# The second tile of scores of batch 0 on the other 64 rows of the array

### Which function is being tuned?

```python
# x: (4, 256, 256), ctx: (4, 256, 64)
Q, K = ctx @ Wq.T, ctx @ Wk.T                      # 4 heads
sim = einsum('bhnd,bhmd->bnm', Q, K) / (sqrt(16) * 4)   # scores, (4, 256, 256)
threshold = top_k(sim, 76)[0][:, :, -1:]
A = sigmoid(sim) * (sim >= threshold)
A = (A + A.swapaxes(-1, -2)) * 0.5
g = sigmoid(gamma_raw)
x = x + (1 - g) * layernorm(x) + g * A
z = layernorm(x)
# top 2 of 8 experts, each gelu(z @ fc1 + b1) @ fc2 + b2, 256 x 256 x 256
out = x + sum over experts of weight * expert(z)
```

### Which lines change?

The context of batch 0 is loaded a second time into partitions 64 to 127, by a DMA that ScalarE issues ahead of its table load. Tile 1 of M @ ctx is written to partitions 64 to 127 of its PSUM bank and copied to the same partitions; tile 1's scores multiply these two, on the other 64 rows of the array. On VectorE the copy of tile 1's scores moves from behind the moments, gathers and variances of x to between the first and the second moment.

```diff
+        ctx_up = sb("ctx_up", [P, N])[D:]
+        u_up = sb("u_up", [P, P])[D:]
...
             def u_of_tile(t):
-                nc.tensor.matmul(U_BANKS[t][0:D, 0:P], m_sb[:], ctx_sb[:, t * P:(t + 1) * P], start=True,
+                rows = slice(t * D, (t + 1) * D)
+                nc.tensor.matmul(U_BANKS[t][rows, 0:P], m_sb[:], ctx_sb[:, t * P:(t + 1) * P], start=True,
                                  stop=True).then_inc(u_ready, 1)
             def sim_of(b):
                 for t in range(TILES):
                     pe.wait_ge(u_copied, TILES + b if b else t + 1)
+                    if b == 0 and t:
+                        pe.wait_ge(ctx_up_in, 16)
                     n0 = b * N + t * P
-                    nc.tensor.matmul(tiled(SIM_BANKS[b][t])[:, t, :], u_sb[:, n0:n0 + P],
-                                     ctx_sb[:, b * N:(b + 1) * N], start=True, stop=True).then_inc(sim_ready, 1)
+                    up = b == 0 and t
+                    nc.tensor.matmul(tiled(SIM_BANKS[b][t])[:, t, :], u_up if up else u_sb[:, n0:n0 + P],
+                                     ctx_up if up else ctx_sb[:, b * N:(b + 1) * N], start=True,
+                                     stop=True).then_inc(sim_ready, 1)
...
             def u_copy_tile(t):
                 act.wait_ge(u_ready, t + 1)
-                nc.scalar.activation(u_sb[:, t * P:(t + 1) * P], U_BANKS[t][0:D, 0:P], ACT.Copy,
+                dst = u_up if t else u_sb[:, 0:P]
+                nc.scalar.activation(dst, U_BANKS[t][t * D:(t + 1) * D, 0:P], ACT.Copy,
                                      scale=SIM_SCALE).then_inc(u_copied, 1)
...
+            nc.scalar.dma_start(ctx_up, attn[:, 2 * D:2 * D + N]).then_inc(ctx_up_in, 16)
             nc.scalar.preload_act_table(ACT.Gelu)
...
             nc.vector.memset(warm[:], 1.0).then_inc(warm_set, 1)
-            ln1(0)
+            ln1_moments(0, 0)
             for t in range(1, TILES):
                 sim_copy(t)
+            for t in range(1, TILES):
+                ln1_moments(0, t)
+            for t in range(TILES):
+                ln1_gather(0, t)
+            for t in range(TILES):
+                ln1_variance(0, t)
             for t in range(TILES):
                 mean(0, t)
```

More of the change, by code:

```diff
@@ L203, in xattn_moe_program @@
         ctx_in = sem("ctx_in")
+        ctx_up_in = sem("ctx_up_in")
         x_in = [sem("x_in0"), sem("x_in_rest")]
```

### Where does the old version spend its time?

The page is one execution under the profiler, slowest core; times in us unless marked ns, Lnnn a source line. Parts: engine busy times, 40 slices in busy tenths (PEclk is TensorE's granted clock), DMA queues, the critical chain, the costliest instruction groups (busy, mean ns, idle before and its releaser), DMA issues.

```text
span 123.8 us, 2780 instructions
## 1 busy us (share of the span) xinstructions
PE 116.0 (94%) x890; PEld 108.1 (87%) x890; DVE 95.5 (77%) x412; ACT 83.7 (68%) x208; POOL 73.8 (60%) x91
## 2 busy tenths in 40 slices
PE   6967997799999999999999999999999999999990
PEld 3633665699999999999999999999999999999990
DVE  0078899889999999999998799999957229722581
ACT  4278798799998786489857954995546455556500
POOL 3069999659899735656695256466943444844400
PEclk9999999999999999999999999999999999999998
DMA  1999969999995000020000000200000002000002
GB/s 48 205 329 410 354 168 164 263 275 166 180 200 114 13 3 0 0 93 3 0 0 0 5 3 0 85 3 5 0 0 0 5 0 85 3 0 5 0 0 85
DMA packets 3488, 10.12 MB, mean 82 GB/s; under 512 B 432, under 2 KB 976, under 8 KB 3472
## 3 DMA queue, kind: packets, MB, share of 16 engines
q0 software_dynamic: 1584, 5.77, 20.9%
q1 hardware_dynamic: 1888, 4.16, 10.4%
HBM read 8.81 MB, written 1.05 MB: 80 GB/s over the span
## 4 chain that ended last, share of the span: by engine, by line
PE 77%; DVE 10%; DMA 4%; POOL 3%; issue 2%; ACT 1%; SPq 0%; DVEq 0%
PE p_h L471 37%; PE p_y L493 34%; DMA x_sb<-x 4%; DVE acc L1121 2%; PE p_g L426 2%; DVE top L940 1%; PE p_a L402 1%; POOL w_lo L697 1%; PE p_x L414 1%; POOL rstd L682 1%; ACT act_waste L562 1%; PE p_s L445 1%; DVE above L900 1%; PE p_a L414 1%; PE p_g L434 1%
## 5 line engine op out<-in xcount | busy, mean ns | idle before, releaser
L718 POOL TENSOR_TENSOR h_lo<-h_act,h_hi 128x512 fp32r<-128x512 f32 x31 | 40.2, 1299 | 29.4 <-ACT h_hi L602 25.6
L594 ACT ACTIVATE h_act<-p_h,small_sb 128x256 f32<-128x256 f32 x64 | 26.7, 469 | 22.4 <-PE p_h L471 22.1
L471 PE MATMUL p_h<-xt_hi,w_hi 128*128 128x256 f32 x128 | 33.0, 281 | 0.1
L1121 DVE SCALAR_TENSOR_TENSOR acc<-p_y,comb,acc 128x256 f32<-128x256 f32 x55 | 23.9, 475 | 11.7 <-PE p_y L493 11.1
L471 PE MATMUL p_h<-xt_hi,w_lo 128*128 128x256 f32 x128 | 32.8, 279 | 0.0
L493 PE MATMUL p_y<-w_hi,h_hi 128*128 128x256 f32 x126 | 25.6, 284 | 0.0
L471 PE MATMUL p_h<-xt_lo,w_hi 128*128 128x256 f32 x128 | 25.3, 280 | 0.0
L493 PE MATMUL p_y<-w_lo,h_hi 128*128 128x256 f32 x126 | 25.0, 279 | 0.0
L493 PE MATMUL p_y<-w_hi,h_lo 128*128 128x256 f32 x126 | 25.0, 280 | 0.0
L471 PEld LDWEIGHTS p_h<-xt_hi,w_hi 128*128 128x128 f32 x128 | 24.0, 188 | 0.4 <-issue 0.4
L471 PEld LDWEIGHTS p_h<-xt_hi,w_lo 128*128 128x128 f32 x128 | 24.1, 188 | 0.0
(11 more groups left out here) (148 smaller groups left out, 192.6 us busy)
## 6 DMA issues: line engine op xcount, KB each, us to landing
w_lo<-w POOLq DMA_DIRECT2D x6, 512.0 KB, 7.2
w_hi<-w POOLq DMA_DIRECT2D x5, 512.0 KB, 7.8
w_sb<-w SPq DMA_DIRECT2D x3, 512.0 KB, 6.8
x_sb<-x SPq DMA_DIRECT2D x1, 768.0 KB, 10.0
out<-acc SPq DMA_DIRECT2D x3, 256.0 KB, 2.5
x_sb<-x SPq DMA_DIRECT2D x1, 256.0 KB, 5.0
out<-acc SPq DMA_DIRECT2D x2, 128.0 KB, 2.0
attn_sb<-attn SPq DMA_DIRECT2D x1, 192.0 KB, 5.6
```

The source lines that it names most:

```text
L471: last = nc.tensor.matmul(tiled(p_h[s % 2])[:, c, :], w_[:, e, 0, k, c * P:(c + 1) * P], v[:, b % 2, k, :], start=n == 0, stop=n == len(pr ...
L594: last = nc.scalar.activation(h_act[:, s % 2, c], tiled(p_h[s % 2])[:, c, :], ACT.Gelu, bias=b1_sb[:, e, c:c + 1])
L718: nc.gpsimd.tensor_tensor(h_lo[:, s % (LAG + 1)], h_act[:, s % 2], h_hi[:, s % (LAG + 1)], ALU.subtract).then_inc(h_lo_ready, 1)
L1121: last = nc.vector.scalar_tensor_tensor(acc[:, b % 2, t], tiled(y_bank(s, t))[:, t, :], comb[:, b, t, e:e + 1], so_far, ALU.mult, ALU.add)
```

### How fast was the old version?

| what | us |
|---|---|
| median of 3 runs (lowest to highest) | 125.14 (124.99 to 125.29) |
| profiled execution, its own time | 125.55 |
| its span in the trace | 123.8 |
| TensorE busy | 116.0 (94%) |
| VectorE busy | 95.5 (77%) |
| ScalarE busy | 83.7 (68%) |
| GpSimd busy | 73.8 (60%) |
| granted TensorE clock, mean | 0.996 |

### Did it help?

Change in run time: +0.94%.

| what | before | after |
|---|---|---|
| median, us | 125.15 (16 runs) | 126.00 (16 runs) |
| lowest to highest, us | 124.85 to 126.37 | 125.62 to 127.48 |
| ratio, 95% interval | | 1.0094 [1.0069, 1.0119] |
| span of the profiled execution | 123.8 | 125.3 |
| time of the profiled execution | 125.55 | 127.20 |

The kernel became slower by 0.85 us in the median; the forecast was 125.05 us with a range to 125.4.

What follows compares the result with a forecast made beforehand. TensorE was taken to bound the kernel from about 23.5 us, behind a serial head; 125.14 - 0.15 (gain left by GpSimd) + 0.05 (context copy) gave about 125.05 us, range 124.7 to 125.4.

Steps and rivals of the forecast that it cites:

- What bounds the kernel: TensorE from about 23.5 us on, hardly pausing again; the change acts in the head before that, one serial chain.
- What the change gains: Head: copy of tile 1's scores at about 6.8 us, its guess near 8.2 instead of 8.62, all behind 0.3 us earlier.
- What it costs GpSimd: Head: variances about 0.35 us later, rstd from 7.62 to about 7.97, first weight cast later by 0.1 to 0.15 us.
- The slack of 0.28 us behind it: GpSimd works unpaused until 18.39 us, then waits 0.28 us for VectorE; at most 0.28 - 0.13 = 0.15 us is gained.
- The copy of the context: First loads: 64 KB more, most of it perhaps fitting ahead of x; charged 0.05 us on x and the whole chain.
- the strongest way to a slower kernel: First loads: the 64 KB copy competes with x, x and w land 0.3 us later, and the time is 125.3 us.

Runs made afterwards that it cites:

- second profile: The kernel before, unchanged, run and profiled again: 125.01 us in the median of 10 runs, the profiled execution 125.02 us.

### Why was the prediction wrong?

**The main cause.** The change makes VectorE do its copy of the second tile's scores, which waits for TensorE, ahead of the second moment of x and of both variances. GpSimd needs the variances for rstd, its reciprocal root of them, and rstd is followed on its list by 8.0 us of work, nearly all on weights, without a wait. rstd starts at 7.32 us in the second profile of the kernel before, a usual execution of 125.02 us, and at 8.20 in the profile of the changed kernel (8.19 in a usual execution of it with one later GpSimd pass moved). The end of GpSimd's last pass in that list moves from 16.07 to 16.97. A VectorE operation that shares SBUF with that pass is held until then, and so the input of the experts, xn, moves from 21.31 to 22.21. The kernel is late by that: 0.83 us in its usual times. (xn at 22.21 and 101.9 us behind it make a span of 124.1 us; the 11 usual executions of the changed kernel have 123.8 to 124.3.) The order alone, with all products on the old rows, took 126.2 us; with the order put back and all else of the change kept, the kernel took 125.31 us against 125.17 for the kernel before beside it (125.21 against 124.98 in the lower groups of times).

**What bounds the kernel.** That everything from the experts on follows the head one to one was right: the span less the start of xn is 101.8 to 102.0 us in seven profiles of eight.

**What the change gains.** It was said that the copy could run at about 6.8 us, tile 1's first guess near 8.2, and that all behind it would come 0.3 us earlier. Copy and guess came nearly as said (6.96, and both guesses between 8.21 and 8.54). But the affine terms behind them need rstd, and VectorE waited for it until 9.03, where they had started at 9.05 in the first profile and at 8.82 in the usual one. The gain ended there. The products on the other rows were worth 0.25 us beside the same order without them, and showed no gain in the old order.

**What it costs GpSimd.** The variances were to end 0.35 us later, and GpSimd's first cast 0.1 to 0.15 us later, since it had 0.25 us of slack on its weight. This step is mis-sized: against that usual execution rstd moved by 0.88 us and the cast by 0.87 (8.60 to 9.47). In the old order rstd starts 1.24 or 1.25 us after the first use of x in all five profiles, while TensorE is still at the scores if x is early. In the new order it starts 1.24 to 1.27 us after the copy of the scores, and the copy waits for TensorE: with x used at 6.50 us it started at 6.92, 0.04 us behind the end of the scores. Counted from x alone the changed kernel loses just the forecast 0.35 us (1.59 against 1.24), and the other 0.53 of the 0.88 us is x, used at 6.61 and not at 6.08. But an earlier x could help the new order only as far as the scores allow, which ended at 6.76: an estimate from these rows is a copy at 6.80 and rstd at about 8.05 us, still 0.73 us behind the usual 7.32. The 0.25 us was no slack of the kernel. It was a wait for a weight that came late in the one execution I read; in the second profile the cast follows rstd with no wait at all. The profile I read also had x at 6.38 us where others have it at 6.08 or 5.55. With x that late the old order has little idle time to fill ahead of the scores, so the new order looked nearly free. It was not free even then: with x used at 6.38 us in both, the order alone moved rstd by 0.84 us, from 7.62 to 8.46, where 0.35 was forecast. The profiled execution's own time, 125.55 us, stood above the highest of the three times beside it, 125.29, and should have been the warning.

**The slack of 0.28 us behind it.** The forecast let the two engines run side by side until 18.39 us, with GpSimd waiting 0.28 us at the end. This step failed outright, and by a coupling that no semaphore shows. VectorE's op on chosen, which picks each row's threshold, reads two operands from SBUF while GpSimd passes over SBUF, and VectorE gets past it only with the end of GpSimd's pass: the next VectorE op starts at 16.05, 16.34, 16.59, 16.94, 17.19 and 17.19 us in six profiles, where the pass ended at 16.07, 16.37, 16.62, 16.97, 17.21 and 17.23 (by its own rows the op on chosen ends 0.03 to 0.05 us behind the pass). It took 0.29, 0.37, 0.62, 1.00, 0.98 and 0.99 us, and 0.22 us in both kernels where the pass was moved away. Moving it took the usual time of the changed kernel from 125.97 to 125.46 us, not all the way back, as GpSimd's list was still late. So VectorE inherits GpSimd's delay whole, and the 0.28 us opens again behind it, in the changed kernel as before. The Trainium skill, page "SBUF — State Buffer", section "Who interferes with whom", has the rule: a VectorE instruction with two SBUF inputs contends with a GpSimd instruction that reads SBUF; the port pair that they share is an exclusive lock, and the order of issue decides who blocks. The traces agree: the pass had started first in all six. The first profile already showed it: 0.62 us for an op whose median in the same trace is 0.26.

**The copy of the context and the strongest way to a slower kernel.** 0.05 us was charged for the 64 KB, and 0.3 us if they compete with x, which would give 125.3 us. The term was too small. In all three profiles with the copy SyncE took 0.81 us to issue the load of x and not 0.57, x was used at 6.50 to 6.61 us against 5.55 to 6.38 in the five without it, and the products ahead of the scores started some 0.1 to 0.3 us later (4.20 to 4.32 us against 3.99 to 4.08), which takes part of what the products on the other rows gain. Its price in the kernel's time is not settled: with the copy and those products in the old order the median of 10 runs was 0.14 us above the kernel before, 0.23 in the lower groups, inside the interval. It isn't the main cause of the slower kernel: the order alone, without the copy, is slower still.

**What stays open.** Why some executions, of both kernels, are 1.2 us longer or more. The profiled one of the changed kernel shows half-rate products until about 26 us, worth 1.2 us. They were 5 of 16 times after and 1 of 16 before, but 6 of 25 and 3 of 19 in later sets of runs of the kernel before, so nothing is charged to the change for it. What share they have in the ratio of 1.0094, beyond the 0.7% of the usual times, stays open too.

### What carries over to other kernels?

An instruction that waits, put ahead of ones whose data is there, delays everybody who needs those, also on other engines: before moving it up, follow each result behind it to its reader, and that reader's whole list. An idle gap at the end of an engine's list is slack only if the engine it waits for wasn't itself held by that list; look for a short op that takes several times its median and ends with another engine's pass. And compare the profiled execution's time with the others before taking landings of DMAs from it.

### What did the runs show of the hardware?

- VectorE could use the same load of x, issued second in its queue, at 5.55, 6.08 and 6.38 us in three executions that issue the same DMAs ahead of it.
- A VectorE op of 16 columns on two SBUF operands was held up to 0.8 us (1.00 against 0.22) by a GpSimd tensor-tensor pass of 1.26 us over SBUF, and the next VectorE op started 0.02 to 0.04 us before the end of that pass in six profiles.
- With a 64 KB load issued by ScalarE at 0.72 us, SyncE's issue of the load of x took 0.81 us in three profiles, against 0.57 in the five without it.
- Two 64-row float32 products on the two halves of the array alternated pass by pass, 1.51 us for both against 2.07; the two products ahead of them, each 64x64 weights against 128 columns, took 0.69 us (4.20 to 4.89) against 1.11 (3.99 to 5.10).
- TensorE's products started 0.21 us apart for some 2 us in one execution while the granted clock of the stretch read 1.00.
